# Two decay banks per half, and GpSimd instructions of 1024 columns, in the selective-scan stage of a four-layer graph network

## The chip, the cores and the metric

One core of one Trainium2 chip runs the whole program. The metric is device time in microseconds (us) from the first instruction to the last of one execution. TensorE is called PE, VectorE DVE, ScalarE ACT, GpSimd POOL and SyncE SP, as in the profile.

## The reference

Four graph layers on 4096 nodes with 128 channels, each followed by a residual and a layer norm. The first three are finished before the stage that is changed. The fourth ends in a selective scan (Mamba) over the 4096 rows, with 256 inner channels and 16 states:

```python
h = relu(adj @ x @ gcn_w + gcn_b);  h = layernorm(h) * ln_g + ln_b
xz = h @ w_in;  xc, z = xz[:, :256], xz[:, 256:]
u = silu(causal_conv4(xc) + conv_b);  dbc = u @ w_xp
dt = softplus(dbc[:, :8] @ w_dt + b_dt);  B, C = dbc[:, 8:24], dbc[:, 24:]
# for each row: hst = exp(dt * A) * hst + dt * B * u ;  ys = hst @ C      (16 states per channel)
y = (ys + u * D_skip) * silu(z);  out = layernorm(x + y @ w_out)
```

## The kernel before

The stage is `fast_mamba`. Channels lie on partitions, so the 256 channels are two **halves** h = 0, 1 of 128 partitions (NH = 2). The 4096 rows are eight **chunks** of CH = 512 (NC = 8). Within a chunk the 16 states (S = 16) are taken one after the other; one state of one chunk is a **turn** t, 128 turns in all, and n = t % 16 is its place in the chunk.

What one turn does, for both halves:

- `act_main` (ACT, L1524): the decay exp(dt * A_n) into the PSUM banks `DA[h]`, one bank per half.
- `pool_main` (POOL, L1566), here called *dBu*: dtu * B_n into a pair of SBUF buffers `w_pairs[pair(t)]`, one instruction per half.
- `dve_main` (DVE, L1625): the scan, a `tensor_tensor_scan` per half. In a **V turn** it writes a PSUM bank `W[h]`; in a **P turn** (n in `POOL_C`) it writes in place into the w pair.
- the **product** with C_n: in V turns on DVE (L1631), right behind the scan; in P turns on POOL (L1574), two turns later.
- `act_keep` (ACT, L1515): copies the last column of the scan into `state`.
- `pe_sum` (PE, L1423): adds the product of each half into the PSUM banks `Y[h]` by a product with the identity; it comes in PE's turn t+1 for a V turn and t+3 for a P turn (`sums_at`). The trace shows each f32 matmul of PE as two.

Beside the turns, chunk c+1 is prepared during chunk c. The tables PE_STEPS, ACT_STEPS and DVE_STEPS say in which turn of chunk c each engine does each step: `h`, `hT` (transpose), `z0`, `z1`, `x0`, `x1` (the convolution, L1393), `dbc` (L1399), `dt0`, `dt1` (L1408), and ACT's evacuations of them; softplus is built from `exp`, `p`, `a`, `ln` and `bc` (steps `a` and `bc` are DVE's, `p` and `ln` ACT's). `p` and `ln` borrow the banks `W`. PE also does, in each of the first 15 turns of chunks 0 to 4, 6 or 7 matmuls of the product adj @ x for chunk c+3 (`pe_ax`, L589, "ax" below; 96 per chunk). Chunks 5 to 7 have none.

When a chunk's last sum is there, DVE closes it in turn 0 of the next one (`dve_gate`, two instructions per half, L1638 and L1641); `first_of_chunk` makes PE's first sum of the new chunk wait for that **gate**. Later PE multiplies by w_out (`pe_out`, L1434), DVE adds the residual and takes statistics (`dve_out`), POOL takes the root (`pool_norm`), ACT scales (`act_out`) and SP stores.

Every engine works through its own list in the order in which the code emits it, and stands at each `wait_ge`. Waits that matter here: the decay of turn t and half h waits for the scan of turn t-1 and half h (one bank per half); dBu of turn t waits until the pair it writes has been summed; POOL's product waits for `kept`; ACT's steps wait for PE's steps and the other way round.

## Time and profile before

| | us |
|---|---|
| median of 3 runs | 1308.77 (1307.91 to 1308.92) |
| the profiled execution, its own time | 1309.37 |
| span of its trace | 1307.6 |
| busy in the span: PE / DVE / ACT / POOL | 1080.6 / 888.8 / 562.4 / 571.5 |

The changed stage begins with its preparations at 636 us; the first scan starts at 704.42 us and the last product ends near 1287 us. Everything ahead of that is untouched. In the profile "busy" is the time in which an engine executes; a row's bracket shows how long the engine stood idle before it and which instruction's end let it go on.

### The profile page before, as it was taken

Reading aid. Unit: us, or ns where it says so; the run is one execution under the profiler, and the core shown is the slowest. Engines: PE = TensorE matmul, PEld = TensorE weight load, DVE = VectorE, ACT = ScalarE, POOL = GpSimd, SP = SyncE. Lnnn points to the kernel's source line nnn. Section 1 sums busy time; section 2 is a strip of 40 time slices with the busy share of each in tenths; the row PEclk is TensorE's granted clock in tenths of the full one; section 3 lists DMA queues with packets and bytes.
Section 4 is the critical chain, followed back from the end, with each engine's and each line's share of the span. In section 5 each row is a group of like instructions: output and inputs, shape, how many; then the busy total and the mean of one; then the engine's idle time right before and its main releaser. Section 6 shows DMA issues by size and latency. Waiting matters only on the chain.

```text
span 1307.6 us, 17087 instructions
## 1 busy us (share of the span) xinstructions
PE 1080.6 (83%) x5955; PEld 598.2 (46%) x5955; DVE 888.8 (68%) x1755; ACT 562.4 (43%) x1068; POOL 571.5 (44%) x533
## 2 busy tenths in 40 slices
...
GB/s 305 271 294 324 322 331 303 1 1 1 1 1 1 2 1 1 1 1 1 17 2 88 101 128 105 115 130 114 130 106 130 97 117 135 99 129 122 138 129 34
DMA packets 64397, 141.38 MB, mean 108 GB/s; under 512 B 8744, under 2 KB 13616, under 8 KB 64304
## 3 DMA queue, kind: packets, MB, share of 16 engines
...
q8 instruction: 49, 0.80, 0.3%
q14 instruction: 44, 0.36, 0.1%
...
## 4 chain that ended last, share of the span: by engine, by line
PE 21%; POOL 12%; issue 7%; DVE 5%; ACT 5%; DVEq 0%; POOLq 0%; ACTq 0%
PE bank L1423 9%; PE bank L589 6%; PE bank L1393 4%; POOL z L1566 4%; POOL z L1574 3%; POOL big L1566 2%; ACT bank L1524 2%; POOL big L1574 1%; PE bank L1399 1%; DVE bank L1638 1%; DVE z L1631 1%; PE bank L1408 1%; DVE bn L1579 1%; ACT big L1486 1%; PE bank L1387 1%
## 5 line engine op out<-in xcount | busy, mean ns | idle before, releaser
L1423 PE MATMUL bank<-z,ident 128*128 128x512 f32 x368 | 196.9, 671 | 61.4 <-DVE z L1631 45.5
L1566 POOL TENSOR_TENSOR z<-big 128x512 f32<-128x512 f32 x184 | 228.4, 1268 | 8.9 <-PE bank L1423 8.7
L1524 ACT ACTIVATE bank<-big,alog 128x512 f32<-128x512 f32 x256 | 171.2, 687 | 107.8 <-DVE bank L1625 62.2
L589 PE MATMUL bank<-big,z 128*128 128x512 fp8e4 x768 | 181.4, 382 | 6.4 <-PEq L597 3.9
L611 PE MATMUL bank<-z,big 128*128 128x387 bf16 x1024 | 171.8, 330 | 16.9 <-DVE z L663 16.9
L484 PE MATMUL bank<-z,big 128*128 128x384 bf16 x1024 | 173.8, 328 | 3.3 <-DVE z L538 3.3
L348 PE MATMUL bank<-ident_bf,q_mem 128*128 128x128 bf16 x1024 | 121.2, 292 | 62.1 <-DVE q_mem L398 61.9
L1625 DVE TENSOR_TENSOR_SCAN z<-bank,state,z 128x512 f32<-128x512 f32 x104 | 127.3, 1268 | 37.7 <-ACT bank L1524 33.5
L1423 PEld LDWEIGHTS bank<-z,ident 128*128 128x128 f32 x368 | 75.1, 212 | 160.6 <-DVE z L1631 68.1
L367 ACT CAST big<-bank 128x1024 fp8e4<-128x1024 bf16 x128 | 126.5, 1022 | 50.2 <-PE bank L348 50.1
L1574 POOL TENSOR_TENSOR z<-z,big 128x512 f32<-128x512 f32 x104 | 129.6, 1268 | 26.1 <-ACT state L1515 25.9
L611 PEld LDWEIGHTS bank<-z,big 128*128 128x128 fp8e4 x1024 | 99.9, 98 | 88.8 <-DVE z L663 17.3
L1625 DVE TENSOR_TENSOR_SCAN bank<-bank,state,z 128x512 f32<-128x512 f32 x80 | 99.1, 1282 | 53.4 <-ACT bank L1524 43.3
L484 PEld LDWEIGHTS bank<-z,big 128*128 128x128 fp8e4 x1024 | 100.4, 98 | 70.7 <-DVE z L538 4.0
L589 PEld LDWEIGHTS bank<-big,z 128*128 128x128 bf16 x768 | 74.4, 98 | 120.2 <-issue 47.3
L348 PEld LDWEIGHTS bank<-ident_bf,q_mem 128*128 128x128 bf16 x1024 | 91.9, 132 | 73.1 <-DVE q_mem L398 66.2
L398 DVE TENSOR_SCALAR q_mem<-z 128x1024 bf16<-128x1024 f32 x128 | 87.6, 693 | 35.1 <-PE bank L348 15.8
L1423 PE MATMUL bank<-big,ident 128*128 128x512 f32 x144 | 83.3, 708 | 29.9 <-DVE big L1631 17.7
L605 POOL TENSOR_TENSOR den<-mvs,neg_half 128x4 f32<-128x4 f32 x16 | 16.2, 1010 | 181.2 <-DVE mvs L675 181.2
L404 DVE SCALAR_TENSOR_TENSOR z<-z,q_mem 128x1024 f32<-128x1024 f32 x76 | 92.6, 1218 | 0.0
L1566 POOL TENSOR_TENSOR big<-big 128x512 f32<-128x512 f32 x72 | 89.4, 1269 | 0.0
L462 POOL TENSOR_TENSOR st_b<-st_a,neg_half 128x4 f32<-128x4 f32 x8 | 8.3, 1063 | 180.2 <-DVE st_a L520 180.2
...
## 6 DMA issues: line engine op xcount, KB each, us to landing
z<-in_adj_dram SPq DMA_DIRECT2D x128, 512.0 KB, 6.1
big<-bc_rows SPq DMA_DIRECT2D x256, 256.0 KB, 3.5
...
```

The lines of the kernel that those rows point to most:

```text
L348: last = nc.tensor.transpose(bank[p % 4][:, :].bitcast(BF16)[:, b * P:(b + 1) * P], q01[:, p % 2, b * P:(b + 1) * P], ident_bf[:, :])
L367: nc.scalar.copy(big[:, p * PW:(p + 1) * PW], bank[p % 4][:, :].bitcast(BF16), saturate=False)\
L398: nc.vector.tensor_scalar(q01[:, p % 2, :], a, 1.0, None, ALU.is_equal).then_inc(q_rdy, 1)
L404: nc.vector.scalar_tensor_tensor(out=a, in0=a, scalar=1.0, in1=q01[:, p % 2, :], op0=ALU.mult, op1=ALU.not_equal, accum_out=miss[:, p:p + ...
L484: nc.tensor.matmul(bank[2 + r % 6][:, 0:3 * D], at8[:, r, jb, :], z1[:, jb, 0:3 * D], start=(jb == 0), stop=False)
L589: last = nc.tensor.matmul(l3_bank(k)[:, :], z1[:, jb, part * D:(part + 1) * D], at8[:, 4 * k:4 * k + 4, jb, :], start=(i == 0), stop=(i == ...
L611: last = nc.tensor.matmul(bank[r % 8][:, 0:ZW - 1], at8[:, r, jb, :], z2[:, jb, 0:ZW - 1], start=(jb == 0), stop=(jb == T - 1))
L1423: nc.tensor.matmul(Y[h][:, :], ident[:, :], w_pairs[pair(t)][h], start=first_of_chunk(t), stop=last_of_chunk(t)).then_inc(m["summed"], 1)
L1524: nc.scalar.activation(DA[h][:, :], own(c)["dt"][h], ACT.Exp, scale=Aneg[:, h, n:n + 1])\
L1566: nc.gpsimd.tensor_tensor(w_pairs[pair(t)][h], own(c)["dtu"][h], bs[t % BUFS], ALU.mult)\
L1574: nc.gpsimd.tensor_tensor(w, w, cs_[s % BUFS], ALU.mult).then_inc(m["prod_p"], 1)
L1625: nc.vector.tensor_tensor_scan(to, DA[h][:, :], w, state[:, h, n:n + 1], ALU.mult, ALU.add)\
```

## The change

1. **Decay banks.** The four banks that were `W[0:2]` and `DA[0:2]` become `DA[h][t % 2]`. A V turn's scan writes back into its own decay bank. The decay of turn t now waits for `kept` of turn t-2. `p` borrows the bank of turn 13 and `ln` that of turn 14, so the decays of turns 13 and 14 wait for `a` and `bc`.
2. **Wide GpSimd instructions.** dBu, POOL's product and dt * u each do both halves as 128x1024 with one semaphore step for both; the row B_n or C_n is read twice by a broadcast. `act_keep` of a P turn is one copy of 128x2.
3. **Shares.** `POOL_C` has 8 turns in place of 9: V turns are now 0, 2, 5, 7, 9, 12, 14, 15 (before: 0, 2, 5, 8, 10, 14, 15).
4. **Places.** The steps move, DVE does its steps between scan and product, and `pe_out`, `dve_out`, `act_out`, `pool_norm` and `pool_dtu` move by two turns.

```diff
-            Y, W, PB, DA = bank[1:3], bank[3:5], bank[5], bank[6:8]
+            Y, PB, DA = bank[1:3], bank[5], [[bank[3], bank[6]], [bank[4], bank[7]]]
+            def decay(t, h):
+                return DA[h][t % 2]
+            def sp_bank(k, n, h):
+                return decay((k - 1) * S + n + 1, h)
...
+            def free(act, t, h):
+                act.wait_ge(m["kept"], NH * (t - 2) + h + 1)
             def act_main(act, t):
                 if n == 0:
                     act.wait_ge(m["dt_rdy"], NH * c + NH)
+                if n == SP_P + 1 and k < NC:
+                    act.wait_ge(m["sp_a"], NH * k + NH)
+                if n == SP_LN + 1 and k < NC:
+                    act.wait_ge(m["dt_rdy"], NH * k + NH)
                 for h in range(NH):
-                    if t:
-                        act.wait_ge(m["scanned"], NH * (t - 1) + h + 1)
-                    nc.scalar.activation(DA[h][:, :], own(c)["dt"][h], ACT.Exp, scale=Aneg[:, h, n:n + 1])\
+                    if t >= 2:
+                        free(act, t, h)
+                    nc.scalar.activation(decay(t, h)[:, :], own(c)["dt"][h], ACT.Exp, scale=Aneg[:, h, n:n + 1])\
...
             def pool_main(pool, t):
-                for h in range(NH):
-                    if before is not None:
-                        pool.wait_ge(m["summed"], summed(before) + h + 1)
-                    nc.gpsimd.tensor_tensor(w_pairs[pair(t)][h], own(c)["dtu"][h], bs[t % BUFS], ALU.mult)\
-                        .then_inc(m["dBu_rdy"], 1)
+                if before is not None:
+                    pool.wait_ge(m["summed"], summed(before) + NH)
+                nc.gpsimd.tensor_tensor(wide[pair(t)], own(c)["dtu2"], both(bs[t % BUFS]), ALU.mult)\
+                    .then_inc(m["dBu_rdy"], NH)
                 if t >= 2 and is_pool(t - 2):
-                    for h in range(NH):
-                        pool.wait_ge(m["kept"], NH * s + h + 1)
-                        nc.gpsimd.tensor_tensor(w, w, cs_[s % BUFS], ALU.mult).then_inc(m["prod_p"], 1)
+                    pool.wait_ge(m["kept"], NH * s + NH)
+                    nc.gpsimd.tensor_tensor(w, w, both(cs_[s % BUFS]), ALU.mult).then_inc(m["prod_p"], NH)
...
-                        dve_main(dve, t)
+                        dve_scan(dve, t)
+                        for k, step in steps(DVE_STEPS, t):
+                            dve_prep(dve, seq, k, step)
+                        if not is_pool(t):
+                            dve_product(dve, t)
                         if n == 0 and c:
                             dve_gate(dve, seq, c - 1)
-                        if n == 10 and c:
+                        if n == 12 and c:
                             dve_out(dve, seq, c - 1)
...
-        PE_STEPS = [("h", -3), ("hT", 1), ("z0", 2), ("z1", 3), ("x0", 4), ("x1", 5), ("dbc", 6), ("dt0", 7), ("dt1", 8)]
+        PE_STEPS = [("h", -3), ("hT", 0), ("z0", 1), ("z1", 2), ("x0", 3), ("x1", 5), ("dbc", 8), ("dt0", 9), ("dt1", 10)]
-        SP_P, SP_LN = 9, 11
+        SP_P, SP_LN = 12, 13
```

PE, in chunk 3, from `dbc` to the product with w_out, before. L1423 is a sum (x2 for one turn), L589 is ax, L1408 the two dt steps:

```order
L1399 MATMUL bank<-big,wxp 104x512 x2
L589 MATMUL bank<-big,z 128x512 x7
L1423 MATMUL bank<-z,ident 128x512 x2
L1408 MATMUL bank<-big,wdt 128x512
L589 MATMUL bank<-big,z 128x512 x6
L1408 MATMUL bank<-big,wdt 128x512
L589 MATMUL bank<-big,z 128x512 x7
L1423 MATMUL bank<-big,ident 128x512 x2
L1423 MATMUL bank<-z,ident 128x512 x2
L1434 MATMUL bank<-wout,big 128x128 x8
```

And now, where L1430 is the sum, L1406 `dbc`, L1415 dt0 and dt1, L1441 the product with w_out:

```order
L1406 MATMUL bank<-big,wxp 104x512 x2
L589 MATMUL bank<-big,z 128x512 x7
L1430 MATMUL bank<-z,ident 128x512 x2
L1415 MATMUL bank<-big,wdt 128x512
L589 MATMUL bank<-big,z 128x512 x6
L1430 MATMUL bank<-big,ident 128x512 x2
L1415 MATMUL bank<-big,wdt 128x512
L589 MATMUL bank<-big,z 128x512 x6
L1430 MATMUL bank<-big,ident 128x512 x2
L1441 MATMUL bank<-wout,big 128x128 x8
```

`dbc` stood in turn 6 and dt1 in turn 8; now they stand in turns 8 and 10, so that two more turns' ax and sums lie ahead of dt1 on PE.

ACT, in chunk 2, from the evacuation of dt1 (relu and abs, then `exp`), before. L1524 is a turn's decay, L1515 its `act_keep`, L1499 `p`:

```order
L1486 ACTIVATE big<-bank,bdt 128x512
L1489 ACTIVATE q_mem<-bank,bdt 128x512
L1493 ACTIVATE z<-z 128x512
L1493 ACTIVATE q_mem<-q_mem 128x512
L1524 ACTIVATE bank<-big,alog 128x512 x2
L1515 COPY state<-bank 128x1 x2
L1499 ACTIVATE bank<-z 128x512
L1499 ACTIVATE bank<-q_mem 128x512
L1524 ACTIVATE bank<-big,alog 128x512 x2
L1515 COPY state<-z 128x1 x2
L1524 ACTIVATE bank<-big,alog 128x512 x2
```

And now, with L1542 the decay, L1521 and L1524 `act_keep` of P and V turns, L1506 `p`, L1513 `ln`:

```order
L1493 ACTIVATE big<-bank,bdt 128x512
L1496 ACTIVATE q_mem<-bank,bdt 128x512
L1500 ACTIVATE z<-z 128x512
L1500 ACTIVATE q_mem<-q_mem 128x512
L1542 ACTIVATE bank<-big,alog 128x512 x2
L1521 COPY state<-z 128x2
L1506 ACTIVATE bank<-z 128x512
L1506 ACTIVATE bank<-q_mem 128x512
L1542 ACTIVATE bank<-big,alog 128x512 x2
L1524 COPY state<-bank 128x1 x2
L1513 ACT_TABLE_LOAD
L1513 ACTIVATE bank<-z 128x512
```

The evacuation stood between the decays of turns 8 and 9; now it stands between those of turns 11 and 12, still ahead of the later decays in ACT's one list. The copies of P turns are single.

POOL, in chunk 2, around dt * u (L1550), before; L1566 is dBu, L1574 the product, L1537 to L1542 `pool_norm`:

```order
L1566 TENSOR_TENSOR z<-big 128x512 x4
L1574 TENSOR_TENSOR z<-z,big 128x512 x2
L1566 TENSOR_TENSOR big<-big 128x512 x2
L1537 TENSOR_TENSOR mst<-omv,lnc 128x4
L1538 TENSOR_TENSOR onb<-omv,lnc 128x4
L1540 TENSOR_TENSOR mst<-mst,neg_half 128x4
L1542 TENSOR_TENSOR onb<-onb,mst 128x4
L1566 TENSOR_TENSOR big<-big 128x512 x2
L1574 TENSOR_TENSOR z<-z,big 128x512 x2
L1550 TENSOR_TENSOR big<-big 128x512 x2
L1566 TENSOR_TENSOR z<-big 128x512 x2
L1574 TENSOR_TENSOR big<-big 128x512 x2
```

And now, with L1585 dBu, L1592 the product and L1566 dt * u:

```order
L1592 TENSOR_TENSOR z<-z,big 128x1024
L1585 TENSOR_TENSOR big<-big 128x1024
L1592 TENSOR_TENSOR z<-z,big 128x1024
L1585 TENSOR_TENSOR z<-big 128x1024
L1555 TENSOR_TENSOR mst<-omv,lnc 128x4
L1556 TENSOR_TENSOR onb<-omv,lnc 128x4
L1558 TENSOR_TENSOR mst<-mst,neg_half 128x4
L1560 TENSOR_TENSOR onb<-onb,mst 128x4
L1585 TENSOR_TENSOR z<-big 128x1024
L1592 TENSOR_TENSOR big<-big 128x1024
L1566 TENSOR_TENSOR big<-big 128x1024
L1585 TENSOR_TENSOR z<-big 128x1024
```

Each pair of 128x512 instructions is one of 128x1024, and turn 15 now carries a product and dt * u, where turn 13 had both before.

## Rows read from the trace of the kernel before

**Rows 1.** Busy time by chunk, gate end to gate end (the windows view).

```profile
core 0: us, PE busy (x) PEld busy (x) DVE busy (x) ACT busy (x) POOL busy (x), PEclk, DMA share, GB/s
704.42:784.61 80.19, 68.56 (x202) 29.40 (x202) 59.18 (x70) 46.29 (x103) 71.08 (x64) 0.94 0.35 113
858.77:933.80 75.03, 69.30 (x218) 30.72 (x218) 57.95 (x74) 44.25 (x98) 67.84 (x62) 0.95 0.37 118
1008.86:1083.27 74.41, 65.33 (x206) 28.91 (x206) 57.79 (x75) 44.17 (x98) 66.33 (x61) 0.98 0.36 116
1083.27:1155.70 72.43, 54.93 (x122) 22.70 (x122) 57.89 (x75) 43.85 (x97) 66.62 (x60) 0.86 0.37 120
1155.70:1230.53 74.83, 56.03 (x112) 22.70 (x112) 56.17 (x67) 41.96 (x92) 67.02 (x59) 0.80 0.40 121
1230.53:1287.15 56.62, 37.12 (x73) 15.30 (x74) 46.19 (x52) 23.96 (x61) 55.03 (x48) 0.76 0.35 115
```

**Rows 2.** Waits from 690 to 1250 us: total, times, longest.

```profile
DVE bank L1625 <- ACT bank L1524: 63.1, 27, 4.3
DVE z L1625 <- ACT bank L1524: 33.5, 17, 3.6
POOL z L1574 <- ACT state L1515: 25.9, 12, 3.7
```

**Rows 3.** PE's timeline in chunk 2: start, us, instruction, count.

```profile
868.54 1.67 PE L589 MATMUL bank<-big,z 128*128 128x512 fp8e4 x7
870.05 1.88 PE L1423 MATMUL bank<-big,ident 128*128 128x512 f32 x4
871.77 3.60 PE L1393 MATMUL bank<-q_mem,z 128*128 128x512 f32 x8
...
889.70 1.12 PE L1408 MATMUL bank<-big,wdt 8*128 8x512 f32 x2
...
920.36 3.78 PE L1423 MATMUL bank<-z,ident 128*128 128x512 f32 x4 [3.13 <-DVE z L1631]
```

**Rows 4.** ACT's timeline in chunk 2: the evacuation of dt1.

```profile
893.41 0.69 ACT L1486 ACTIVATE big<-bank,bdt 128x512 f32<-128x512 f32 x1
```

**Rows 5.** DVE's timeline from there to the next gate.

```profile
896.33 2.46 DVE L1625 TENSOR_TENSOR_SCAN z<-bank,state,z 128x512 f32<-128x512 f32 x2
...
899.88 2.46 DVE L1625 TENSOR_TENSOR_SCAN bank<-bank,state,z 128x512 f32<-128x512 f32 x2
902.25 1.27 DVE L1631 TENSOR_TENSOR z<-bank,big 128x512 f32<-128x512 f32 x2
903.43 0.68 DVE L1647 TENSOR_TENSOR q_mem<-bank,xs 128x512 f32<-128x512 f32 x1
...
906.22 2.46 DVE L1625 TENSOR_TENSOR_SCAN z<-bank,state,z 128x512 f32<-128x512 f32 x2
...
911.24 4.80 DVE L1625 TENSOR_TENSOR_SCAN big<-bank,state,big 128x512 f32<-128x512 f32 x4
917.26 2.47 DVE L1625 TENSOR_TENSOR_SCAN bank<-bank,state,z 128x512 f32<-128x512 f32 x2 [1.22 <-ACT bank L1524]
...
922.98 2.47 DVE L1625 TENSOR_TENSOR_SCAN bank<-bank,state,z 128x512 f32<-128x512 f32 x2
...
926.55 2.51 DVE L1625 TENSOR_TENSOR_SCAN bank<-bank,state,z 128x512 f32<-128x512 f32 x2
...
931.02 0.76 DVE L1638 SCALAR_TENSOR_TENSOR bank<-big,dsk,bank 128x512 f32<-128x512 f32 x1 [0.69 <-PE bank L1423]
```

**Rows 6.** POOL's groups, shapes apart: busy us, mean ns of one.

```profile
L1566 POOL TENSOR_TENSOR z<-big 128x512 f32<-128x512 f32 x184 | 228.4, 1268 | 8.9 <-PE bank L1423 8.7
L1540 POOL TENSOR_TENSOR mst<-mst,neg_half 128x4 f32<-128x4 f32 x16 | 16.1, 1007 | 1.3
L1537 POOL TENSOR_TENSOR mst<-mvs,lnc 128x4 f32<-128x4 f32 x8 | 1.6, 199 | 14.6 <-DVE mvs L1580 14.6
```

**Rows 7.** POOL's timeline in chunk 7, two neighbours.

```profile
1246.18 2.50 POOL L1574 TENSOR_TENSOR big<-big 128x512 f32<-128x512 f32 x2
1248.64 4.93 POOL L1566 TENSOR_TENSOR z<-big 128x512 f32<-128x512 f32 x4
```

More of the change, by code:

```diff
@@ L1294, in fast_mamba @@
             wink = cut(K * DI).rearrange("p (k d) -> p k d", k=K)
-            z2_pairs = [[cut(CH) for _ in range(NH)] for _ in range(4)]
-            cwb = [z2_pairs[0][0], z2_pairs[0][1]]
-            cw_all = z2f[:, at[0] - 8 * CH:at[0] - 6 * CH].rearrange("p (d k) -> p d k", k=K)
-            w_pairs = z2_pairs + [region(1)[2:4], region(1)[6:8]]
+            wide = [cut(NH * CH) for _ in range(4)]
+            cw_all = wide[0].rearrange("p (d k) -> p d k", k=K)
+            wide += [arena[:, N + i * CH:N + (i + NH) * CH] for i in (2, 6)]
+            wide = [w.rearrange("p (h t) -> p h t", h=NH) for w in wide]
+            w_pairs = [[w[:, h, :] for h in range(NH)] for w in wide]
             osb = qf[:, 0:CH]
@@ L1345, in last_of_chunk @@
                 return t == [s for s in order if s // S == t // S][-1]
-            def last_v(t):
-                return next(s for s in range(t, -1, -1) if not is_pool(s))
+            def decay(t, h):
+                return DA[h][t % 2]
+            def sp_bank(k, n, h):
+                return decay((k - 1) * S + n + 1, h)
             def steps(table, t):
@@ L1497, in act_prep @@
                         if k:
-                            act.wait_ge(m["kept"], NH * last_v((k - 1) * S + SP_P) + h + 1)
-                        nc.scalar.activation(W[h][:, :], ev[h], ACT.Identity, bias=1.0).then_inc(m["sp_p"], 1)
+                            free(act, (k - 1) * S + SP_P + 1, h)
+                        nc.scalar.activation(sp_bank(k, SP_P, h)[:, :], ev[h], ACT.Identity, bias=1.0)\
+                            .then_inc(m["sp_p"], 1)
                 else:
```

95 lines of the change are left out of this document (43 added, 52 removed).

## The prediction

> **What bounds the kernel now.** I read the windows view first, cut at the end of each gate [rows 1]. Chunk 0 runs from the first scan at 704.42 to the first gate's end at 784.61; from there each chunk takes about 75 us (74.16, 75.03, 75.06, 74.41, 72.43, 74.83), and chunk 7, which prepares nothing, 56.62. The reader is to see two things. No engine fills 75 us: POOL has 67 of them, DVE 58, PE 69 in the chunks that carry ax and 55 in those that don't. And ax is no bound by itself, since chunks 5 and 6 are hardly shorter without it.
>
> The waits view says what the rest is: DVE stood 63.1 + 33.5 us (and 11.4 more in a third group) for decays of ACT [rows 2], 108 us over seven and a half chunks. With one bank per half the next decay can't begin before the scan of this turn, so whatever ACT does between two decays, a wait for PE above all, is paid by DVE at once. POOL then stands for `kept`, which comes from the same list of ACT.
>
> Then the timelines, for the order of things in one chunk with ax. From the gate's end at 858.77, PE works nearly without a gap through sums, ax, z0 to dt1, and ACT takes dt1 at 893.41 [rows 4]. From there DVE works with little waiting to the gate at 931.02 [rows 5]. So a chunk is two stretches: **one set by PE's list, up to dt1, and one set by DVE's**. The price of PE's pieces by start spacing [rows 3]: 7 ax in 1.51 us (0.216 each), a turn's sum 1.72, one convolution 3.44 (0.43 for each of its 8 rows), so z0, z1 0.86 each and dbc 1.72; a dt step about 1.1. Check on the stretch as it was: 6 sums 10.3, 45 ax 9.7, z 1.7, x 6.9, dbc 1.7, dt 2.2 = 32.5 us of 893.41 - 858.77 = 34.6. It holds.
>
> **The change, part by part.**
>
> *Two banks.* ACT may compute the decay of turn t+1 once turn t-1 is kept, so one turn ahead (2.4 us of scan in a P turn, 3.6 with its product). That covers each of ACT's own steps but not a wait of ACT for PE that goes on from turn to turn. The 15 us per chunk that DVE waits can go only as far as PE's list and POOL's list allow.
>
> *POOL's price.* No row shows 1024 columns. By duration 128x4 costs 199 ns and 128x512 1268 ns [rows 6], 2.10 ns a column; two of 512 columns start 2.46 us apart [rows 7], one of 1024 would take 2.46 - 0.15 = 2.30 us, one fixed part saved. Bounds: 2.46, if the fixed part is not saved, and 2.15, if it is saved twice over. I take 2.30, since the slope is read over the whole span of 4 to 512. A page speaks to how such a row is to be read: the Trainium skill, Perfetto Trace Analysis, the section GPSIMD Engine Instruction, wants GpSimd timed by start spacing and not by duration. Here the two differ: durations give 2 x 1268 = 2.54 us a pair, spacing 2.46. By durations the saving per pair would be 0.20 instead of 0.15, 5 us over 25 pairs and 8 chunks as against 3.8.
>
> *POOL's list.* Before: 16 dBu, 9 products, one dt * u = 26 pairs x 2.46 = 64, and two norms of 1.6 (three of 0.20, one of 1.01 [rows 6]) = 67 [rows 1]. After: 25 x 2.30 + 3.3 = 60.8 us.
>
> *DVE's list.* One product pair more, 1.2 us: 59.1.
>
> *PE's list up to dt1.* This speaks against the change. The first sum may not begin before the gate, and dt1 now stands in turn 10. Ahead of it stand 9 sums 15.5, ax of turns 2 to 10 (58 matmuls) 12.5, z 1.7, x 6.9, dbc 1.7, dt 2.2 = 40.5 us, 6 more than the 34.6. ACT takes dt1 at gate + 40.7.
>
> *From dt1 to the gate.* ACT's evacuation, `exp` and the first decay behind it take 896.33 - 893.41 = 2.9 us [rows 4, 5] and now let scan 12 go. DVE then has, each from [rows 5]: scan and `a` 3.55, product 1.18, `dve_out` 2.79, scan 13 and `bc` 5.02, then a new wait, since decay 14 waits for `bc`: one decay of 0.69 and two handovers, 0.9; scan 14, statistics, product 5.72 (922.98 - 917.26); scan 15 and product 3.57; scan 0 and product 3.7; gate 2.78. Sum 29.2. Behind decay 14 on ACT stand `keep` 13 and `h`; DVE alone waits for it. PE stands idle before sum 14 (its list is done some 5 us earlier) and comes back at half clock, as at 920.36, where four rows took 3.78 instead of 1.88 [rows 3]; so the gate waits some 1.2 us for sums 15 and 13.
> Chunk with ax: 40.7 + 2.9 + 29.2 + 1.2 = **74.0**, against 74.7. Four of them (the last without ax in the following turn 0, 1 us less): 295, against 298.7: **-3.7**.
>
> *Chunks 5 and 6, no ax.* PE's stretch shrinks by 12.5, so POOL's list decides. Behind scan 1 (gate + 2.4) POOL has 14 instructions up to dBu 12: 0.3 + 14 x 2.30 = 32.5, so scan 12 starts at gate + 34.9. ACT is there too: `dbc` follows sum 7 at about gate + 25, and its three evacuations take a turn each. Then 29.2 and 0.5 for the sums: **64.6**. Two: 129.2, against 147.3: **-18.1**.
>
> *Chunk 7.* 0.3 + 19 x 2.30 + 1.6 = 45.6 behind scan 1 (gate + 2.4) to dBu 15, then scan and product 3.6: gate + 51.6, against 56.6: **-5.0**.
>
> *Start.* Behind dt of half 0, three of POOL's instructions (3 x 1.23 = 3.7) led to the first scan at 704.42 [rows 1]; now two wide ones (4.6) behind dt of half 1, which DVE gives two instructions of 0.65 later: **+2.2**, 706.6.
>
> *Chunk 0.* Only four pairs, so dBu of turn t needs the sum of t-4, and PE has ax and the same 40.5 us up to dt1, from about +5. dt1 at +46, dBu 12 at +51, then 29.2 - 2.8 (no `dve_out`) and 1 to 2 for sums: 79 to 80, as the 80.2 of before: **0**.
>
> *Nothing:* copies of P turns (off the path now), the loads of B and C (same distance: issued at the same product), the end (20 us behind the last product).
>
> Sum: +2.2 + 0 - 3.7 - 18.1 - 5.0 = **-24.6**. The profiled execution took 1309.37, so 1284.8; the median lies 0.6 lower, so **1284**.
>
> **Rivals.**
>
> 1. *PE's list doesn't hold up the chunks with ax.* Then all chunks with preparation run at POOL's 64.6, and chunk 0 near 72: 4 x 9.4 + 8 = 45 us more, 1239; half of it 1261. For it: PE idles 6 us per chunk now. Against: the 40.5 us are matmuls in one list behind one gate. 0.10, most of it at half.
> 2. *New waits of ACT for PE or of POOL for sums eat more.* Sums are waited for whole now, `dbc` to dt1 is a chain PE-ACT-PE-ACT over three turns. 2 us in each of seven chunks and half the gain in 5 and 6: 14 + 9 less gain, 1307 at worst, 1296 in the middle. 0.17.
> 3. *Slower: the wide instruction costs more than its two halves.* A buffer read twice through a broadcast occurs in no row of POOL. In chunks 5 and 6 it decides once 25 W + 3.3 passes 75, at W = 2.87; at W = 3.1 every chunk takes 81 us: 8 x 6 = 48, 1350. 0.06. A milder form is DVE and POOL slowing each other. The trace shows pairs of scans at 2.51 beside a never idle POOL and 2.46 elsewhere [rows 5]: 0.05 x 128 = 6 us at most. The Trainium skill, GPSIMD Engine Reference, Key points, has the two share SBUF interfaces, with contention for DVE instructions with two SBUF inputs; the scan and the product here have one of two inputs in PSUM, so the rule would not bite.
> 4. *It does nothing:* PE's six us more up to dt1 are paid in 5 and 6 too. 0.04.
>
> **How the numbers follow.** Forecast 0.63, with a range of its own of 1276 to 1293: W from 2.15 to 2.46 moves chunks 5, 6, 7 and the start by -7 to +7.5. Rival 1 0.10, rival 2 0.17, rivals 3 and 4 0.10. The range of 8 in 10 takes in half of rival 1 and more than the middle of rival 2: 1262 to 1299. The measurement tells 0.2% (2.6 us) from no change: faster takes the forecast, rival 1, nearly all of rival 2: 0.87; same 0.05; slower 0.08.
>
> **What the changed profile would show.** Right: chunks 1 to 4 at 73 to 75 us from gate to gate, with DVE's waits for decays gathered just ahead of scans 10 to 12 behind ACT's evacuations of dbc, dt0 and dt1, and PE without a gap from the gate to dt1; chunks 5 and 6 at 63 to 67 with POOL over 90% busy; POOL's wide instruction with a mean of 2.34 us; a new wait of 0.9 before scan 14; first scan near 706.6. Wrong: chunks with ax well under 72 (the reading of PE's list fails), or chunks 5 and 6 still over 70 (POOL or ACT's chain mis-sized), or a mean of POOL's wide instruction of over 2.6.

## The result, and the profile after

| | before | after |
|---|---|---|
| median of 4 runs | 1308.85 (1307.91 to 1309.63) | 1288.22 (1287.13 to 1288.86) |
| ratio, 95% interval | | 0.9842 [0.9825, 0.9859] |
| span of the profiled execution | 1307.6 | 1285.3 |

The kernel is 20.6 us faster, 1.6%. The forecast of 1284 was 4.2 us too low. The windows view of after, cut at the first scan and at each gate's end, with the columns of [rows 1]:

```profile
704.61:791.20 86.59, 73.35 (x212) 31.41 (x212) 60.22 (x71) 46.51 (x97) 65.72 (x36) 0.89 0.32 108
791.20:865.51 74.31, 69.09 (x220) 30.97 (x218) 58.90 (x76) 43.05 (x91) 62.78 (x34) 0.95 0.38 124
...
938.27:1012.34 74.07, 68.70 (x218) 30.71 (x218) 58.92 (x77) 43.46 (x91) 61.71 (x34) 0.95 0.37 122
...
1085.06:1149.37 64.31, 51.63 (x122) 21.93 (x122) 58.66 (x77) 42.77 (x89) 60.91 (x34) 0.89 0.41 136
1149.37:1212.97 63.60, 49.46 (x108) 20.42 (x108) 57.06 (x69) 40.07 (x83) 60.01 (x30) 0.88 0.42 138
1212.97:1265.05 52.08, 35.00 (x73) 14.60 (x74) 46.80 (x54) 21.59 (x51) 48.18 (x25) 0.85 0.36 120
```

Against [rows 1] the reader is to see that the gain lies almost wholly in chunks 5 and 6, where POOL is now busy for 60.9 of 64.3 us, and that chunk 0 became longer. Chunk by chunk, all of them from the first scan and the gates' ends of the two timelines:

| | start | c0 | c1 to c4 | c5 + c6 | c7 |
|---|---|---|---|---|---|
| before | 2.8 | 80.2 | 298.7 | 147.3 | 56.6 |
| after | 5.05 | 86.6 | 293.9 | 127.9 | 52.1 |
| difference | +2.25 | **+6.4** | -4.8 | -19.4 | -4.5 |
| forecast | +2.2 | 0 | -3.7 | -18.1 | -5.0 |

"Start" runs from the last `bc` instruction of the preparations to the first scan. The differences sum to -20.0. Besides, the untouched part ahead was 2.1 us shorter in this execution; over the twelve kernels of the experiments, the same point fell between 699.3 and 704.1 us, so nothing is to be read from it. The tail behind the last product varies too, from 19.9 to 23.6 us over all kernels (20.4 in before, 20.1 in after). Differences of a few us between two medians are therefore checked against the chunks below.

The waits view from 690 to 1250 us, as in [rows 2]:

```profile
POOL z L1585 <- PE bank L1430: 29.7, 17, 9.5
POOL z L1592 <- ACT state L1521: 21.9, 13, 2.5
DVE bank L1631 <- POOL z L1585: 18.6, 6, 8.6
DVE bank L1631 <- ACT bank L1542: 18.6, 12, 2.8
DVE z L1631 <- ACT bank L1542: 17.2, 11, 3.0
DVE big L1631 <- ACT bank L1542: 11.8, 6, 3.0
```

DVE's waits for decays fell from 108 us to 47.6. One thing is new: POOL waits 29.7 us for sums, 9.5 us of it at once, in chunk 0.

### The profile page after: what moved, and what is told of

The parts are those of the page before. It is cut to its first block and busy times, and to the rows that moved or that the text cites. A ratio compares the mean times of both kernels' runs of the same rounds, so it can differ in the third digit from the quotient of the medians.

```text
span 1285.3 us, 16792 instructions
## 1 busy us (share of the span) xinstructions
PE 1067.8 (83%) x5955; PEld 593.1 (46%) x5955; DVE 896.6 (70%) x1771; ACT 554.7 (43%) x1004; POOL 524.4 (41%) x317
## 5 line engine op out<-in xcount | busy, mean ns | idle before, releaser
L1430 PE MATMUL bank<-z,ident 128*128 128x512 f32 x368 | 194.6, 663 | 54.0 <-DVE z L1638 46.6
L1585 POOL TENSOR_TENSOR z<-big 128x1024 f32<-128x1024 f32 x92 | 215.8, 2355 | 30.5 <-PE bank L1430 29.7
L589 PE MATMUL bank<-big,z 128*128 128x512 fp8e4 x768 | 186.5, 390 | 4.9 <-DVE z L714 2.3
L1542 ACT ACTIVATE bank<-big,alog 128x512 f32<-128x512 f32 x256 | 166.4, 685 | 39.3 <-DVE big L1620 24.0
L348 PE MATMUL bank<-ident_bf,q_mem 128*128 128x128 bf16 x1024 | 118.3, 287 | 66.3 <-DVE q_mem L398 66.1
L1631 DVE TENSOR_TENSOR_SCAN bank<-bank,state,z 128x512 f32<-128x512 f32 x94 | 115.6, 1276 | 50.3 <-POOL z L1585 18.6
L1430 PEld LDWEIGHTS bank<-z,ident 128*128 128x128 f32 x368 | 74.8, 209 | 145.3 <-DVE z L1638 69.7
L589 PEld LDWEIGHTS bank<-big,z 128*128 128x128 bf16 x768 | 75.8, 100 | 122.4 <-issue 50.6
L1631 DVE TENSOR_TENSOR_SCAN z<-bank,state,z 128x512 f32<-128x512 f32 x90 | 110.1, 1268 | 23.6 <-ACT bank L1542 17.2
L1592 POOL TENSOR_TENSOR z<-z,big 128x1024 f32<-128x1024 f32 x45 | 106.0, 2355 | 21.9 <-ACT state L1521 21.9
L1430 PE MATMUL bank<-big,ident 128*128 128x512 f32 x144 | 74.9, 647 | 19.9 <-DVE big L1638 16.8
L1585 POOL TENSOR_TENSOR big<-big 128x1024 f32<-128x1024 f32 x36 | 84.6, 2356 | 3.9 <-PE bank L1430 3.7
```

What stands on the lines that cost most here:

```text
L348: last = nc.tensor.transpose(bank[p % 4][:, :].bitcast(BF16)[:, b * P:(b + 1) * P], q01[:, p % 2, b * P:(b + 1) * P], ident_bf[:, :])
L589: last = nc.tensor.matmul(l3_bank(k)[:, :], z1[:, jb, part * D:(part + 1) * D], at8[:, 4 * k:4 * k + 4, jb, :], start=(i == 0), stop=(i == ...
L1430: nc.tensor.matmul(Y[h][:, :], ident[:, :], w_pairs[pair(t)][h], start=first_of_chunk(t), stop=last_of_chunk(t)).then_inc(m["summed"], 1)
L1542: nc.scalar.activation(decay(t, h)[:, :], own(c)["dt"][h], ACT.Exp, scale=Aneg[:, h, n:n + 1])\
L1585: nc.gpsimd.tensor_tensor(wide[pair(t)], own(c)["dtu2"], both(bs[t % BUFS]), ALU.mult)\
L1592: nc.gpsimd.tensor_tensor(w, w, both(cs_[s % BUFS]), ALU.mult).then_inc(m["prod_p"], NH)
```

## The experiments

Lengths of all chunks, in us, from the timelines of the profiled executions; a gate's end is read at the start of the scan behind it, and c7 ends with the last product.

| kernel | c0 | c1 | c2 | c3 | c4 | c5 | c6 | c7 |
|---|---|---|---|---|---|---|---|---|
| before | 80.2 | 74.2 | 75.0 | 75.1 | 74.4 | 72.4 | 74.8 | 56.6 |
| after | 86.6 | 74.3 | 72.8 | 74.1 | 72.7 | 64.3 | 63.6 | 52.1 |
| 1 no ax | 80.5 | 64.3 | 64.3 | 65.4 | 64.3 | 65.4 | 63.6 | 52.1 |
| 2 ax moved | 88.3 | 69.4 | 68.1 | 68.1 | 68.1 | 64.3 | 63.6 | 52.2 |
| 3 one bank | 86.4 | 74.3 | 72.8 | 74.0 | 72.7 | 65.3 | 64.2 | 52.7 |
| 4 narrow POOL | 85.1 | 74.6 | 73.8 | 72.8 | 72.7 | 65.1 | 63.9 | 53.6 |
| 5 old tables | 86.2 | 79.3 | 77.9 | 79.5 | 77.8 | 82.1 | 75.7 | 52.2 |
| 6 wide alone | 84.3 | 75.7 | 74.9 | 75.0 | 74.6 | 72.6 | 74.4 | 55.1 |
| 7 ax at the head | 79.5 | 68.1 | 68.1 | 68.1 | 68.1 | 64.3 | 63.6 | 52.2 |
| 8 chunk 0 later | 86.0 | 72.9 | 73.6 | 72.7 | 72.7 | 64.5 | 63.6 | 52.2 |
| 9 same turn | 88.8 | 79.6 | 76.4 | 77.2 | 76.4 | 79.1 | 73.8 | 52.2 |
| 10 same turn, one bank | 88.5 | 79.5 | 76.4 | 77.1 | 76.4 | 81.1 | 79.0 | 52.7 |
| 11 mixed | 81.1 | 66.9 | 66.6 | 66.1 | 68.1 | 65.6 | 64.6 | 51.4 |
| 12 best | 81.1 | 66.2 | 66.2 | 66.2 | 65.4 | 64.3 | 63.2 | 51.4 |

The kernel before gave 1310.4 us beside experiments 1 to 4, 1309.3 beside 5 to 8, 1308.6 beside 9 to 11 and 1310.5 beside 12. A ratio is always to the runs of before on the same chip.

### 1. After without ax: does PE's list hold the chunks?

```diff
-if c + 3 < NC and n < 15:
-    pe_ax(pe, c + 3, n * 32 // 5, (n + 1) * 32 // 5)
+if c + 3 < NC and n in (0, 14):
+    pe_ax(pe, c + 3, 0 if n == 0 else 3 * T - 1, 1 if n == 0 else 3 * T)
```

> The changed kernel without 94 of the 96 ax matmuls of PE in each of chunks 0 to 4 (so adj @ x of chunks 3 to 7 is left out but for two terms, and their output is not the reference's). Theory PE's list (chunks 1 to 4 last as long as PE's list from the gate to dt1 plus 33 us): that list shrinks by 12.5 us, POOL's list takes over, and chunks 1 to 4 go from 73.5 to about 64.5 as chunks 5 and 6 are; chunk 0 loses some 9. Together about 45 us: 1243. Rival ACT's chain (ACT's evacuations, table loads and handovers set the pace, not PE's amount of work): chunks 1 to 4 stay within 2 us of 73.5, 1280 to 1288. Rival DVE: same.

Measured: 1251.01 us, 0.9554 [0.9538, 0.9569]. Chunks 1 to 4 fell from 293.9 to 258.3 us and now run like 5 and 6. In such a chunk scan 12 waits for nothing and POOL's list has no gap before it; PE is busy for 52 of 64 us. So ax on PE, and no wait of ACT or DVE, makes the difference of 9 us between a chunk that carries it and one that doesn't. Chunk 0 fell too, by 6.1. The whole came out 8 us above the 1243 that I had expected: chunk 0 gave 6 of its 9 us, chunk 5 became 1.1 longer (a wait of 1.03 at its gate), and the tail took 23.6 us.

### 2. After with the ax of turns 2 to 10 moved behind dt1

```diff
-    pe_ax(pe, c + 3, n * 32 // 5, (n + 1) * 32 // 5)
+    pe_ax(pe, c + 3, sum(AX_SHARE[:n]), sum(AX_SHARE[:n + 1]))
+AX_SHARE = (6, 7, 4, 4, 4, 4, 4, 4, 4, 4, 4, 10, 11, 11, 15)
```

> The changed kernel with the same 96 ax matmuls per chunk shared out otherwise over PE's turns 0 to 14: 6, 7, then 4 in each of turns 2 to 10, then 10, 11, 11, 15, so that 36 instead of 58 stand between the first sum and dt1. Theory PE's list: 22 x 0.216 = 4.7 us less up to dt1, and PE's 5 us of idling before sum 14 take up what was moved; 3 to 4.7 us off each of chunks 0 to 4, 15 to 22 in all: 1266 to 1273. Rival ACT's chain: no change, 1286 to 1290.

Measured: 1270.07 us, 0.9692 [0.9676, 0.9709]. All the work is still done. Turns 2 to 10 hold 36 matmuls in place of 58, 22 x 0.216 = 4.75 us less ahead of dt1, and chunks 2 to 4 fell by 5.1 on average (219.6 to 204.3), each to the same 68.1. The rest is the wait at the gate, which after has in chunks 1 and 3 (1.29 and 1.25 us) and not in 2 and 4: chunk 3 fell by 6.0, chunks 2 and 4 by 4.6. PE's timeline of chunk 3 ahead of it, first in after, then here (start, duration, instruction, idle time ahead of it and who ended it):

```profile
993.78 1.88 PE L1430 MATMUL bank<-z,ident 128*128 128x512 f32 x4
...
1000.65 3.78 PE L1430 MATMUL bank<-big,ident 128*128 128x512 f32 x4 [5.00 <-DVE big L1638]
1004.23 2.70 PE L589 MATMUL bank<-big,z 128*128 128x512 fp8e4 x6
```

```profile
917.69 2.97 PE L589 MATMUL bank<-big,z 128*128 128x512 fp8e4 x13
920.50 1.88 PE L1430 MATMUL bank<-z,ident 128*128 128x512 f32 x4
922.84 1.98 PE L1430 MATMUL bank<-z,ident 128*128 128x512 f32 x4 [0.46 <-DVE z L1638]
...
926.39 1.98 PE L1430 MATMUL bank<-z,ident 128*128 128x512 f32 x4 [0.28 <-DVE z L1638]
```

In after, PE idles for 5.0 us and the sum behind it takes 3.78 us in place of 1.88: the lower of the clock's two levels, 1.2 GHz. In chunk 2 of after the same wait is followed by a shorter stretch at that level:

```profile
927.89 3.48 PE L1430 MATMUL bank<-z,ident 128*128 128x512 f32 x4 [4.99 <-DVE z L1638]
931.16 1.70 PE L589 MATMUL bank<-big,z 128*128 128x512 fp8e4 x6
```

From the late sum to the next one the granted clock is 0.50 in chunk 3 and 0.65 in chunk 2; the six ax between them take 2.70 us in chunk 3 and 1.70 in chunk 2, where the gate does not wait. With ax in the same place it idles for 0.46 and 0.28 us, the sums take 1.98, and the granted clock of the chunk is 1.00 in place of 0.95. The gate's first instruction waits for nothing in any chunk, where in chunk 3 of after it waits 1.25 us. Chunk 0 got worse, 88.3: the ax of turns 11 to 14 stands ahead of sums that POOL waits for there.

### 3. After with the wait of one bank put back: what are the banks worth?

```diff
 for h in range(NH):
+    if t >= 1:
+        act.wait_ge(m["scanned"], NH * (t - 1) + h + 1)
     if t >= 2:
         free(act, t, h)
```

> The changed kernel with one wait more: the decay of turn t and half h also waits for the scan of turn t-1 and half h, as with one bank per half; the banks still alternate. Theory two banks (they are what let chunks 5 and 6 fall to POOL's list): chunks 5 and 6 go up by 6 to 10 each, chunks 0 to 4 by 1 to 4 each, since each evacuation of ACT is again paid by DVE: 1288 + 20 to 35 = 1308 to 1323. Rival (the moved steps and the wide instructions did it, the second bank little): under 1294.

Measured: 1291.98 us, 0.9865 [0.9848, 0.9881]; after was at 0.9842 in its own comparison. By the timelines the banks are worth 0 in chunks 0 to 4, 1.0 in chunk 5, 0.6 in chunk 6 and 0.6 in chunk 7. The waits view from 690 to 1250 us:

```profile
ACT bank L1544 <- DVE z L1633: 51.0, 61, 3.8
ACT bank L1544 <- DVE bank L1633: 27.5, 33, 6.5
...
DVE z L1633 <- ACT bank L1544: 17.7, 12, 3.0
DVE bank L1633 <- ACT bank L1544: 17.0, 13, 2.8
...
DVE big L1633 <- ACT bank L1544: 13.2, 7, 3.0
```

ACT's decays stand often, for 98 us with those behind the third group (19.4), but DVE waits for decays for 47.9 us in all, as in after (47.6). The decay is back in time nearly everywhere. The reading that two banks took the 108 us of [rows 2] away has fallen.

### 4 and 6. The wide instruction: after without it, before with it

Experiment 4 makes two instructions of 512 columns of each wide one, with a semaphore step each; experiment 6 puts the wide dBu, product and dt * u into the kernel before and, besides laying their buffers side by side, changes nothing else. The edit of 4 at dBu:

```diff
-nc.gpsimd.tensor_tensor(wide[pair(t)], own(c)["dtu2"], both(bs[t % BUFS]), ALU.mult)\
-    .then_inc(m["dBu_rdy"], NH)
+for h in range(NH):
+    nc.gpsimd.tensor_tensor(w_pairs[pair(t)][h], own(c)["dtu"][h], bs[t % BUFS], ALU.mult)\
+        .then_inc(m["dBu_rdy"], 1)
```

> The changed kernel with every wide instruction of POOL cut into its two halves of 512 again, each with its own semaphore step. Theory fixed part (a pair costs 2.46 instead of 2.31 us): +2 in each of chunks 5 and 6, +3 in chunk 7, 0 in chunks 1 to 4 (PE's list), +1 to +3 in chunk 0, and -2.2 at the start, since the first scan waits for one half only: +6 to +8 in sum, 1294 to 1296. Rival (half of the gain is the wide instruction's): 1298 or more. Rival (nothing): within 2 us of 1288.

> The kernel before with the wide instructions of POOL alone: dBu, POOL's product and dt * u for both halves in one instruction of 1024 columns; banks, steps and the 9 P turns as before. Theory fixed part: only chunk 7 is set by POOL's list there, -3; +2.2 at the start; -1 to -2 over the others: within 2 us of before, ratio 0.998 to 1.001. Rival (the wide instruction brings much of the gain): ratio 0.993 or less. Rival (coupling the halves costs, each scan waits for the whole): 1.004 or more.

Measured: experiment 4, 1291.02 us, 0.9858 [0.984, 0.9876]; experiment 6, 1315.66 us, 1.0047 [1.003, 1.0064], **slower** than before. POOL's groups of dBu (L1585) and of dt * u (L1566) in after (busy, mean ns; idle ahead) and its timeline in chunk 7:

```profile
L1585 POOL TENSOR_TENSOR z<-big 128x1024 f32<-128x1024 f32 x92 | 215.8, 2355 | 30.5 <-PE bank L1430 29.7
L1566 POOL TENSOR_TENSOR big<-big 128x1024 f32<-128x1024 f32 x8 | 18.8, 2346 | 48.9 <-DVE big L1620 48.9
```

```profile
1234.31 2.34 POOL L1592 TENSOR_TENSOR z<-z,big 128x1024 f32<-128x1024 f32 x1
1236.62 2.34 POOL L1585 TENSOR_TENSOR z<-big 128x1024 f32<-128x1024 f32 x1
1238.93 2.34 POOL L1585 TENSOR_TENSOR big<-big 128x1024 f32<-128x1024 f32 x1
```

The starts are 2.31 us apart, and 2.46 in the pair of [rows 7]. The instruction is as cheap as forecast, 0.15 us below two of 512. But in chunk 5 undoing it costs only 0.8 us of the 25 x 0.15 = 3.75 that POOL's list grew, in chunk 6 0.3, in chunk 7 1.5; the first scan comes 1.0 earlier behind the preparations and chunk 0 is 1.5 shorter. These cancel: from the last `bc` instruction to the last product both kernels take 565.6 us. What remains of the difference is the tail, 22.9 us against 20.1, where the granted clock of PE was 0.66 against 0.78. So 1291 lies below the 1294 to 1296 that I had expected, and the stage owes the wide instruction nothing that can be read. That a half that is ready earlier gives back the fixed part is my reading. In experiment 6, where my forecast was no change and the rival (coupling the halves costs) came true, the fusion costs: 4.1 us in chunk 0, 1.5 in chunk 1, and the start, while chunk 7 gains 1.5. Its product must wait until both halves are kept:

```profile
POOL z L1577 <- ACT state L1518: 42.6, 21, 5.0
...
POOL big L1577 <- ACT state L1518: 21.0, 9, 4.7
```

These are 63.6 us from 704 to 1280; in before the same two groups have 25.9 and 15.1.

### 5. After with the tables of before

```diff
-PE_STEPS = [("h", -3), ("hT", 0), ("z0", 1), ("z1", 2), ("x0", 3), ("x1", 5), ("dbc", 8), ("dt0", 9), ("dt1", 10)]
+PE_STEPS = [("h", -3), ("hT", 1), ("z0", 2), ("z1", 3), ("x0", 4), ("x1", 5), ("dbc", 6), ("dt0", 7), ("dt1", 8)]
-SP_P, SP_LN = 12, 13
+SP_P, SP_LN = 9, 11
```

and ACT_STEPS likewise, where each evacuation stands in the turn of PE's step.

> The changed kernel (alternating banks, wide instructions, 8 P turns) with the tables of before: PE_STEPS, ACT_STEPS and SP_P, SP_LN = 9, 11, so that ACT again evacuates each step in the very turn in which PE does it. The run with one bank cost only 3 us, so the gain is not the banks'. Theory steps (ACT no longer waits for PE between two decays, because its steps come one or two turns behind PE's): ACT's waits for x0, dbc, dt come back, softened by one turn of slack; chunks 5 and 6 go from 64 to 68 to 72, chunks 1 to 4 stay at 73 to 75 (PE's list is 6 us shorter up to dt1, DVE's stretch behind it longer): 1296 to 1306. Rival banks: chunks 5 and 6 stay at 64 to 65, 1288 to 1291.

Measured: 1341.28 us, 1.0243 [1.0226, 1.026]: 53 us more than after, and 2.4% slower than before although it has both banks and wide instructions. Chunk 5, which has no ax, takes 82.1 us. DVE waits for decays again, 94.5 + 31.7 us in the two largest groups from 704 to 1280 us. Among ACT's own waits for PE there are 38.0 for the transpose, 34.3 for `h` and 30.3 for the convolution. My expectation of 1296 to 1306 was at least 35 us too low. With the rest of the change in place, then, the new tables decide, and two parts that look like its core gain nothing without them. What the new tables would give in the kernel before was not run, and why the old ones cost 32 us more with two banks, wide instructions and 8 P turns than without is not shown. Which part of the tables matters this kernel doesn't tell; experiment 9 does.

### 9 and 10. After with ACT's steps in the turn of PE's, with two banks and with one

```diff
-ACT_STEPS = [("h", -2), ("hn", 0), ("hT", 1), ("z0", 2), ("z1", 3), ("x0", 5), ("silu", 7), ("stage", 9),
-             ("dt0", 10), ("dt1", 11), ("exp", 11), ("p", SP_P), ("ln", SP_LN)]
+ACT_STEPS = [("h", -2), ("hn", 0), ("hT", 0), ("z0", 1), ("z1", 2), ("x0", 3), ("silu", 5), ("stage", 8),
+             ("dt0", 9), ("dt1", 10), ("exp", 10), ("p", SP_P), ("ln", SP_LN)]
```

Experiment 10 has the wait of experiment 3 as well.

> The changed kernel with ACT's steps hT, z0, z1, x0, silu, stage, dt0, dt1 and exp moved to the very turn in which PE does the step (0, 1, 2, 3, 5, 8, 9, 10, 10), all else as changed, two banks. Theory distance (the gain is that ACT's step stands one or two turns behind PE's, so ACT need not wait for PE with decays behind it): in chunks 1 to 4 the evacuation of dt1, still bound by PE's list, now holds back decay 11 and not 12, so DVE's stretch has one scan more, +2.4 each; chunks 5 and 6 +2 to +5 each as ACT waits for dbc, dt0, dt1: 1300 to 1308. Rival (the distance does nothing, what counts is only how late the steps stand): 1288 to 1291.

> The same with the wait for the scan of turn t-1 ahead of each decay, as with one bank per half. With the moved steps that wait cost 3 us. Theory two means to one end (a second bank and the distance both hide ACT's waits for PE; with the distance gone the bank has more to hide): at least 8 us above the run with two banks in the same call, 1310 to 1320. Rival (the second bank is worth 3 us wherever the steps stand): 2 to 4 us above it.

Measured: experiment 9, 1332.56 us, 1.0179 [1.0162, 1.0196]; experiment 10, 1339.56 us, 1.0231 [1.0214, 1.0248]. PE's list is that of after; only ACT comes one or two turns earlier to the same results, and that costs 44 us. I had expected 12 to 20: the direction was right, the size wrong by more than a factor of two. Chunks 1 to 4 took 15.6 of it (9.6 expected), chunks 5 and 6 took 25 (4 to 10 expected). Chunk 5 of experiment 9 shows why. PE, then ACT, then DVE:

```profile
1139.66 2.42 PE L1430 MATMUL bank<-big,ident 128*128 128x512 f32 x4 [3.01 <-DVE big L1638]
1141.87 3.18 PE L1406 MATMUL bank<-big,wxp 128*104 128x512 f32 x4
```

```profile
1145.09 0.59 ACT L1489 COPY big<-bank 104x512 f32<-104x512 f32 x1 [4.70 <-PE bank L1406]
1145.57 1.30 ACT L1542 ACTIVATE bank<-big,alog 128x512 f32<-128x512 f32 x2
```

```profile
1138.93 1.27 DVE L1638 TENSOR_TENSOR big<-bank,big 128x512 f32<-128x512 f32 x2
...
1146.30 2.47 DVE L1631 TENSOR_TENSOR_SCAN bank<-bank,state,z 128x512 f32<-128x512 f32 x2 [3.74 <-ACT bank L1542]
```

DVE's product lets PE's sum go (1139.66); `dbc` stands behind the sum in PE's list; ACT's evacuation waits 4.70 us for `dbc`, and the decay stands behind the evacuation in ACT's list; DVE's scan waits 3.74 us for the decay. The product of that scan is what the next sum waits for. This is a closed loop through three lists, shown here at one of the eight steps that now share a turn. ACT waits for PE at six of them in this chunk, 22.6 us in all; in chunk 5 of after such waits come to 3.1. PE, idle for 3.01 us, also comes back with a lower clock (granted 0.67 over the sum and `dbc`): `dbc` takes 3.18 us, and 1.88 in chunk 3 of after. My expectation had counted ACT's waits once and let the second bank absorb part of them; I read the difference as this loop, since while it turns PE, ACT and DVE stand one after the other and no lead is built up. That is not shown by a run of its own, and the kernel before has ACT's steps in PE's turns as well, with a chunk 5 of 72.4 us and not 79.1. With ACT one or two turns behind PE the loop is open. The banks are worth 7.0 us here (5.2 in chunk 6 and 2.0 in chunk 5 by the timelines), a little under the at least 8 of the theory and twice their 3 with the distance, still no match for it.

### 7 and 8. Chunk 0: too much of PE's work, or in the wrong order?

Experiment 7 is experiment 2 with 40 of chunk 0's ax in turn 0, where PE otherwise waits for ACT, and 4 in each turn behind it. Experiment 8 puts PE's `hT`, `z0`, `z1` and `x0` of chunk 0 alone one turn later.

```diff
+AX_SHARE = [(40,) + 14 * (4,), (6, 7, 4, 4, 4, 4, 4, 4, 4, 4, 4, 10, 11, 11, 15)]
+share = AX_SHARE[min(c, 1)]
```

```diff
+late = ("hT", "z0", "z1", "x0") if table is PE_STEPS else ()
-return [(k, step) for k in range(1, NC) for step, n in table if (k - 1) * S + n == t]
+return [(k, step) for k in range(1, NC) for step, n in table
+        if (k - 1) * S + n + (k == 1 and step in late) == t]
```

> The skewed shares of ax in chunks 1 to 4 as in the second run, and in chunk 0 forty of the 96 ax matmuls put in turn 0, where PE stood idle for 8.6 us before its first transpose, then 4 in each turn. Theory sums late (chunk 0 has four pairs, dBu of turn t waits for the sum of turn t-4, and those sums come late in PE's list): chunk 0 goes from 86.6 to 78 to 81, chunks 1 to 4 stay at 68 to 69: 1260 to 1264. Rival (chunk 0's waits are between POOL, DVE and ACT, not PE's work): chunk 0 stays at 85 or more, 1268 to 1271.

> The changed kernel with PE's steps hT, z0, z1 and x0 one turn later in chunk 0 alone. Theory head of the list (PE's transpose, first in its list in turn 0 of chunk 0, waits 8.6 us for ACT, and ax, sums 0 and 1 stand behind it): sum 0 comes some 2 to 3 us earlier and chunk 0 shrinks by 2 to 4: 1284 to 1286. Rival (only the amount of PE's work counts): chunk 0 stays within 1 us of 86.6.

Measured: experiment 7, 1262.41 us, 0.9647 [0.9624, 0.967]; experiment 8, 1286.87 us, 0.9829 [0.9813, 0.9846], no more than after (0.9842) by the intervals. Chunk 0 of experiment 7 takes 79.5 us against 88.3 in experiment 2; in experiment 8 it takes 86.0 against 86.6. What after does at its head shows where the time is. PE:

```profile
707.91 1.11 PE L1386 MATMUL bank<-ident,z 128*128 128x128 f32 x4 [8.58 <-ACT z L1460]
...
711.38 2.78 PE L1430 MATMUL bank<-z,ident 128*128 128x512 f32 x4
```

POOL:

```profile
727.24 2.34 POOL L1585 TENSOR_TENSOR z<-big 128x1024 f32<-128x1024 f32 x1 [9.54 <-PE bank L1430]
...
769.97 2.35 POOL L1585 TENSOR_TENSOR z<-big 128x1024 f32<-128x1024 f32 x1 [3.00 <-PE bank L1430]
...
775.34 2.34 POOL L1585 TENSOR_TENSOR z<-big 128x1024 f32<-128x1024 f32 x1 [3.02 <-PE bank L1430]
```

`hT` of chunk 1 now stands in turn 0, behind that turn's ax and ahead of the ax of turn 1 and the first sum, and PE stands 8.58 us before it. The first sum starts 6.8 us behind the first scan, in before 3.2. From then on PE's list is behind, dBu of a turn waits for the sum of the turn four back, and POOL stands 9.5 us once and 3 us twice more. In experiment 7 the wait before `hT` is 1.28 us. Experiment 8 took `hT` out of the way: its first sum starts at +3.2 again, and yet chunk 0 won only 0.6 us, as its rival said. So the order isn't the cause by itself; what counts is the amount of PE's work behind the late start (-7.1 in experiment 7, -6.1 in experiment 1).

### 11 and 12. A version that beats both

With PE's stretch shortened further (3 ax in each of turns 2 to 10), POOL's list comes close to deciding in chunks 1 to 4 too. Experiment 11 therefore tries the balance both ways: one product more for POOL in chunks 1 and 3 (turn 12 a P turn), one less, and so one more for DVE, in 5, 6 and 7; and it takes the 3 ax per turn in chunks 2 and 3 only. Experiment 12 keeps what paid there:

```diff
-return t % S in POOL_C
+c, n = t // S, t % S
+return (n in POOL_C or 1 <= c <= 4 and n == 12) and (c, n) != (7, 10)
+THREE = (6, 7, 3, 3, 3, 3, 3, 3, 3, 3, 3, 13, 13, 14, 16)
+AX_SHARE = [(40,) + 14 * (4,)] + 4 * [THREE]
```

> The kernel with 40 ax matmuls first in chunk 0 and skewed shares in chunks 1 to 4 (1262), with one thing altered per chunk, to be read by chunk. Chunk 1: turn 12 a P turn as well (9): its product leaves DVE's stretch behind dt1, so 68.1 goes to 67. Chunk 2: ax 3 instead of 4 in turns 2 to 10: 9 x 0.216 = 1.9 us less up to dt1, 68.1 to 66.2 to 66.6. Chunk 3: both: 65 to 65.5. Chunk 4: nothing: 68.1. Chunks 5, 6, 7: one P turn fewer (6, 8, 10 become V turns): POOL's list 2.3 shorter and DVE's 1.2 longer: 5 and 6 within 1 us of 64.3 and 63.6 if DVE and POOL are balanced there, 62 if POOL alone sets them; chunk 7 52.2 to 50 to 51. Sum 1253 to 1259. Rival for chunks 2 and 3 (PE's list then overflows behind dt1, where the ax goes): they stay at 68.

> What the run by chunks showed, put together: 40 ax matmuls first in chunk 0; in chunks 1 to 4 ax 3 in each of turns 2 to 10 and turn 12 a P turn; chunks 5 and 6 as in the changed kernel; chunk 7 with turn 10 as a V turn. Theory (a chunk is PE's list up to dt1 plus DVE's behind it, where POOL's doesn't come later): chunks 1 to 4 at 66 each, 5 and 6 at 64.3 and 63.6, chunk 7 at 51.4, chunk 0 at 79.5 to 81: 1253 to 1257, ratio to before 0.957 to 0.961. Rival (the chunks lean on each other, and what one gained the next gives back): above 1258.

Measured: experiment 11, 1258.67 us, 0.9614 [0.9596, 0.9632]; experiment 12, 1254.78 us (1253.24 to 1256.11), 0.9577 [0.9562, 0.9592], 4.2% below before, with all the work done. Relieving POOL in chunks 5 and 6 was a miss (+1.3 and +1.0 against after): the product costs DVE there what POOL saves; in chunk 7 it gave 0.7 where I had expected 1 to 2. Turn 12 as a P turn, alone in chunk 1, gave 1.2 (66.9 for 68.1), since DVE sets the stretch behind dt1 and POOL has room; the 3 ax, alone in chunk 2, gave 1.5 (66.6); both together in chunk 3 gave 2.0 (66.1) and not the 2.6 to 3.1 that I had expected. Chunk 0 took 81.1 us in both experiments, 1.6 more than in experiment 7; scan 14 waits 3.7 us for POOL there in place of 2.2, and I have not followed why. The windows view of experiment 12:

```profile
788.99:855.19 66.20, 65.97 (x218) 29.66 (x218) 57.65 (x75) 43.20 (x90) 64.91 (x35) 1.00 0.44 137
...
1052.99:1117.29 64.30, 53.27 (x123) 22.31 (x123) 58.61 (x76) 42.63 (x89) 60.92 (x34) 0.87 0.43 136
```

A chunk with ax, 66.2 us, now has PE busy for 65.97 at a granted clock of 1.00 and POOL for 64.91. The next gain in such a chunk has to take work away.

## Why the prediction was right, and where it wasn't

- **PE's list up to dt1**, and chunks 1 to 4 from it: right, and shown by experiments 1 and 2. The forecast of 40.7 us from the gate to ACT's evacuation of dt1 can be read in chunk 3 (gate's end at 938.27). PE has no gap from 938.40 to 978.03, where it gives dt1, and ACT takes it at +40.9:

```profile
938.40 1.98 PE L1430 MATMUL bank<-z,ident 128*128 128x512 f32 x4 [0.37 <-DVE big L1648]
...
978.03 1.12 PE L1415 MATMUL bank<-big,wdt 8*128 8x512 f32 x2
```

```profile
979.19 0.69 ACT L1493 ACTIVATE big<-bank,bdt 128x512 f32<-128x512 f32 x1 [1.60 <-PE bank L1415]
```

Rival 1 (the list holds nothing up) is out.
- **From dt1 to the gate**: right in each step of chunk 3 that has a row. Scan 12 at +43.8 (forecast 43.6), a new wait before scan 14 of 0.76 (0.9), 1.25 at the gate (1.2):

```profile
982.11 2.47 DVE L1631 TENSOR_TENSOR_SCAN bank<-bank,state,z 128x512 f32<-128x512 f32 x2 [2.75 <-ACT bank L1542]
...
995.52 2.47 DVE L1631 TENSOR_TENSOR_SCAN bank<-bank,state,big 128x512 f32<-128x512 f32 x2 [0.76 <-ACT bank L1542]
...
1009.55 0.76 DVE L1645 SCALAR_TENSOR_TENSOR bank<-big,dsk,bank 128x512 f32<-128x512 f32 x1 [1.25 <-PE bank L1430]
```

Four such chunks took 293.9 (295). But the forecast put the 1.2 at the gate in all four, and it came in chunks 1 and 3 alone; chunks 2 and 4 took 72.8 and 72.7, the sum without it. The stretch at the lower clock was shorter there (experiment 2), which no term of the forecast had. In experiment 2 the same sum gives 36 + 2.9 + 29.2 = 68.1, with no wait at the gate, and 68.1 was measured.
- **Chunks 5 and 6**: right in size (63.6 and 64.3 for 64.6), and POOL is the busiest there. But POOL's list isn't a hard bound: 3.75 us more of it (experiment 4) moved chunk 5 by only 0.8. That the sum hit is partly luck, as I read it: three bounds, POOL's 60.9, DVE's 58.7 and ACT's chain, lie close together, and the forecast took one of them for the only one.
- **POOL's price**: right, spacing 2.31 (forecast 2.30), mean duration 2.355 (2.34). Rival 3 is out in both forms: neither the broadcast nor a POOL that is 95% busy made anything dearer, and pairs of scans take 2.43 to 2.47. Two slips in the working changed nothing: the savings of 5 and 3.8 us are those of one chunk and not of eight, and rival 3's 48 us on top of 1309 give 1357, not 1350. What the instruction is worth to the kernel was not forecast apart. In place its medians differ by 2 us (0.9858 against 0.9842, intervals that overlap) and the stage by nothing; alone it costs 6 us. So part of rival 3's sign was real, through waits for both halves and not through the price.
- **"Two banks"**: this step gave the banks the credit for DVE's 108 us of waits, and that is wrong. The banks are worth 2 us by the timelines and 3 by the medians (experiment 3). The distance between PE's step and ACT's is worth 44 (experiment 9). The sum came out right because it was made from PE's, POOL's and DVE's lists and took ACT's chain as done, whatever freed it.
- **Start**: right, +2.25 for +2.2. That the first scan came at 704.61 and not at 706.6 is the shorter part ahead of it.
- **"Chunk 0 ... 0"**: the step that failed, +6.4 us, more than the 4.2 by which the median missed. Its first terms were too kind: it let PE begin at +5 without the stand before `hT` at the head of the list, and it counted no wait of POOL for late sums, though it named the four pairs. Of the 6.4, the wide instruction alone gives 4.1 on before (experiment 6) but 1.5 when it is undone in after (experiment 4), so the parts don't add up; how the rest divides between `hT` in turn 0 and the later sums stays open. That PE's load has a share is shown (experiments 1 and 7, -6.1 and -7.1 against after), but even without ax chunk 0 took 80.5 us, and POOL waited 14.4 us for sums in it against 20.4 in after.
- **Rival 2** (new waits) lengthens chunk 0 alone. **Rival 4** is out.
